# Second attention of a gated two-layer model: three small jobs of each batch moved to other steps

### Which function is being tuned?

```python
    def _L1_xattn_ref(query_modal, key_value_modal, Wq, bq, Wk, bk, Wv, bv, Wo, bo):
        ...
        q = _split_heads(query_modal @ Wq.T + bq)
        k = _split_heads(key_value_modal @ Wk.T + bk)
        v = _split_heads(key_value_modal @ Wv.T + bv)
        scale = HEAD_DIM ** (-0.5)
        scores = jnp.einsum('bhnd,bhmd->bhnm', q, k) * scale
        attn = jax.nn.softmax(scores, axis=-1)
        x = jnp.einsum('bhnm,bhmd->bhnd', attn, v)
        x = x.transpose(0, 2, 1, 3).reshape(query_modal.shape)
        return x @ Wo.T + bo
```

### What does the change do?

The sums unit goes from step j = 2 to j = 1, the output unit from j = 5 to j = 8 (behind the last three maxima), and VectorE's copy into `qst` from behind step 6 to behind step 9. The condition under which the first unit of a step is formed ahead of the product with the values now also holds at j = 10, so that `rows` comes ahead of that product there.

```diff
@@ -1145,14 +1145,14 @@
             for j in range(NCH):
                 if keys and j < NTH:
                     units[j].append(("keys", j))
-                if ends and j == 2:
+                if ends and j == 1:
                     units[j].append(("sums", 0))
                 if maxima:
                     units[j] += [("max", m + r) for r in range(MAXIMA[j])]
                     m += MAXIMA[j]
                 if maxima and 0 <= j - VALUES < 6:
                     units[j].insert(PLACE, ("values", j - VALUES))
-                if ends and j == 5:
+                if ends and j == 8:
                     units[j].append(("out", 0))
                 if maxima and j == 10:
                     units[j].append(("rows", 0))
@@ -1363,7 +1363,7 @@
                                                     start=True, stop=True)
                         last.then_inc(s_S, 1)
                     waiting = list(units[j])
-                    if j < 10 and waiting:
+                    if j != NCH - 1 and waiting:
                         form(waiting.pop(0))
                     if (j > 0 and has(b, 0, B - 1)) or (j == 0 and has(b, 1, B)):
 
@@ -1527,7 +1527,7 @@
                             dve.wait_ge(s_dm, at + 4)
                             v.tensor_tensor(mparts[:, 2, :], mrest[:], mparts[:, 1, :], ALU.subtract
                                             ).then_inc(s_mp, 1)
-                    if j == 6 and has(b, -1, B - 2):
+                    if j == 9 and has(b, -1, B - 2):
                         if has(b, 1, B):
                             dve.wait_ge(s_S, NCH * b)
                         dve.wait_ge(s_qm, b + 2)
```

### What did one profiled run look like?

How to read it: one execution, slowest core, us unless ns; L and a number is a source line. 1 busy time by engine, 2 the same in 40 slices (tenths; PEclk the granted TensorE clock), 3 DMA queues, 4 the chain that set the end, 5 groups by cost and what they waited for, 6 DMA issues and landing times. The chain is left out here.

```text
span 1492.8 us, 37799 instructions
## 1 busy us (share of the span) xinstructions
PE 1213.9 (81%) x13724; PEld 776.5 (52%) x13725; DVE 975.4 (65%) x2219; ACT 630.0 (42%) x1023; POOL 435.4 (29%) x376
## 2 busy tenths in 40 slices
PE   4889873794478699999999999999999999935883
PEld 3456552563245455555555555555555555633652
DVE  4466567113686568878778778788788777585333
ACT  2111113342135355555555555555555555622331
POOL 0000004773222233232242242332332422004662
PEclk9899986897589899999999999999999999957997
DMA  7599955895257977787788777878877887030113
GB/s 204 193 312 316 302 141 148 187 221 131 81 145 154 242 141 158 159 160 161 160 158 159 162 162 150 168 155 157 169 161 159 162 157 153 13 85 24 39 39 92
DMA packets 275678, 232.90 MB, mean 156 GB/s; under 512 B 64770, under 2 KB 260618, under 8 KB 275501
## 3 DMA queue, kind: packets, MB, share of 16 engines
q1 hardware_dynamic: 270332, 221.90, 65.5%
q0 software_dynamic: 4480, 8.01, 2.2%
q10 hardware_dynamic: 816, 2.36, 0.5%
HBM read 180.51 MB, written 51.81 MB: 156 GB/s over the span
## 5 line engine op out<-in xcount | busy, mean ns | idle before, releaser
L1498 DVE TENSOR_REDUCE at_mx<-at_psR 112x1 f32<-112x500 f32 x768 | 481.1, 672 | 42.0 <-PE at_psR L1321 19.6
L1421 ACT ACTIVATE at_prob<-at_psS 128x896 f32<-128x896 f32 (+1 forms) x384 | 352.1, 917 | 177.8 <-PE at_psS L1361 173.8
L1321 PE MATMUL at_psR<-all_kst,at_qmx 96*128 96x500 bf16 x768 | 262.0, 383 | 27.3 <-POOL at_qmx L1571 10.4
L1361 PE MATMUL at_psS<-at_qst,all_kst 120*128 120x112 bf16 (+1 forms) x3072 | 217.9, 214 | 8.5 <-DVE at_qst L1513 7.9
L1379 PE MATMUL at_psO<-at_prob,at_val 128*17 128x112 f32 x6144 | 222.9, 263 | 0.6 <-ACT at_prob L1421 0.4
L1361 PEld LDWEIGHTS at_psS<-at_qst,all_kst 120*128 120x128 bf16 (+1 forms) x3072 | 180.7, 100 | 58.6 <-issue 31.0
L1560 POOL TENSOR_TENSOR at_kparts<-at_krest,at_zeros 128x500 bf16<-128x500 f32 x90 | 112.1, 1246 | 331.0 <-DVE at_krest L1491 331.0
L1379 PEld LDWEIGHTS at_psO<-at_prob,at_val 128*17 128x17 f32 x6144 | 125.1, 97 | 126.9 <-issue 105.8
L1437 ACT COPY at_val<-at_psR 128x256 f32<-128x256 f32 (+2 forms) x224 | 73.3, 342 | 224.8 <-PE at_psR L1329 224.8
L1329 PE MATMUL at_psR<-all_c_wvT,at_ctxT 128*128 128x128 f32 (+1 forms) x768 | 122.4, 282 | 16.0 <-DVE at_mx L1498 15.2
L1571 POOL TENSOR_TENSOR at_qmx<-at_qraw,at_qmask 96x896 bf16<-96x896 bf16 x32 | 60.2, 1881 | 253.8 <-DMA at_qraw<-q_parts 245.1
(11 more groups left out here) (264 smaller groups left out, 1478.2 us busy)
## 6 DMA issues: line engine op xcount, KB each, us to landing
all_kst<-k_parts SPq DMA_DIRECT2D x96, 375.0 KB, 6.8
k_parts<-at_kparts SPq DMA_DIRECT2D x270, 125.0 KB
vi_side<-in_ctx SPq DMA_DIRECT2D x32, 768.0 KB, 7.4
vi_ctxT<-in_ctxT SPq DMA_DIRECT2D x16, 1500.0 KB, 8.1
all_kst<-k_parts SPq DMA_DIRECT2D x96, 250.0 KB, 7.3
at_ctxT<-in_ctxT SPq DMA_DIRECT2D x32, 750.0 KB, 4.8
all_kst<-k_parts SPq DMA_DIRECT2D x96, 125.0 KB, 8.1
ff_w<-in_L_w SPq DMA_DIRECT2D x32, 256.0 KB, 6.4
```

The costliest lines, as they stand in the source:

```text
L1321: last = nc.tensor.matmul(R[:, 0:KT], qmx[w][:, PW * p:PW * p + P], kst[w][0:SR, p, KT * i:KT * i + KT], start=True, stop=True)
L1361: last = nc.tensor.matmul(psS[0:n, j % 2, p // 4, PW * (p % 4):PW * (p % 4) + PW], kst[u][:, p, P * j:P * j + n], qst[u][:, PW * p:PW * p ...
L1421: nc.scalar.activation(prob[j % 2][0:n, :].rearrange("p (a q) -> p a q", a=2), psS[0:n, j % 2, :, 0:QW // 2], ACT.Exp).then_inc(s_exp, 1)
L1498: v.reduce_max(mx[:, i, p:p + 1], R[0:PW, 0:KT], axis=AX_X).then_inc(freed, 1)
```

### What were the times without the change?

| | before |
|---|---|
| device time, median of 3 | 1492.15 us (1486.71 to 1492.22) |
| the profiled execution: time, span | 1494.61 us, 1492.8 us |
| PE, DVE, ACT, POOL busy over the span | 81%, 65%, 42%, 29% |
| stretch 900 to 1180 us (second attention): PE, DVE, ACT busy | 261.61, 220.68, 155.15 us of 280 |
| the same stretch: granted clock, DMA share | 1.00, 0.80 |
| sums: reciprocal and product on DVE | 0.86 and 0.27 us |
| output product on PE, update of `x` on DVE | 0.64 and 0.34 us |
| copy `qst` from `qmx` on DVE, mean in 700 to 1200 us | 0.876 us |
| last rows of `qst` on DVE | 1.10 us |
| one maximum on DVE | 0.672 us |

### Faster or slower?

New time over old: 0.969, so faster.

The changed kernel takes 1443.3 us (median of 4; 1442.68 to 1444.64) beside 1489.78 us of the kernel before (1486.71 to 1492.22): a ratio of 0.969, 95% interval 0.9665 to 0.9715. The profiled executions have spans of 1440.9 and 1492.8 us. All of the difference lies in the second attention: the first of its score matmuls began at 422.0 us and the last at 1303.5 us before, at 421.6 and 1251.3 us after.

The account below looks back on a forecast made before the run. The prediction took TensorE to bound the second attention, waiting for VectorE. Gains of 0.57 + 0.34 + 0.3 = 1.2 us a batch, taken as 0.95, times 31 batches made 29 us: 1463 us, range 1449 to 1484.

Parts of the forecast that it names:

- TensorE bounds the stage and waits for VectorE: Second attention: TensorE busy 261.61 of 280 us, waiting nearly only for VectorE; only these waits can shrink.
- The copy's wait goes: Copy moved to step 9, where no maxima follow: TensorE's wait for maxima, 0.57 us a batch, disappears.
- The copy alone takes about 0.3 us: Copy into qst at the batch's end: 0.3 us estimated without GpSimd forming qmx alongside, against 0.89 us before.
- Sums one step earlier: Before step 3: the sums' wait of 0.19 us goes, plus an estimated 0.15 us of backlog behind it.
- The batch's end: Next scores start 0.3 us later, but 0.64 us of output product now fits inside: net gain 0.3 us.
- at most the waits seen; I take 0.95 us: Sum of gains, 1.2 us a batch, lowered to 0.95 because rows ahead of step 10's product makes TensorE wait.
- The way to the slower side: Batch's end: copy keeps 0.88 us, scores delayed, rows block products; 1.2 us lost against 0.9 won; slower: chance 0.05.
- the four waits read: TensorE's waits over ten batches: maxima 5.7 us, small parts 2.9, qst's last rows 2.4, sums 1.9; together 12.9.

### Why was the prediction right in its direction and too small in its size?

The main cause of the outcome, about half of the 3.1%, is that VectorE's copy of `qmx` into `qst` left its place among the maxima. With it moved alone, the kernel ran at 0.9837 of the time before (1471.02 against 1497.41 us on that chip). It cost 0.75 us a batch in step 7: 0.41 because GpSimd's mask product, which forms `qmx`, held it (with that product alone made to start later, step 7 fell from 2.80 to 2.39 us and the kernel ran at 0.9861 of before), and 0.34 as VectorE work between maxima whose banks TensorE needs back. The output product moved alone gave 0.6% and the sums 0.2%; with the copy's 1.6% that is 2.4%. Each of those two moves, made alone, also lengthened the copies' meetings with the mask product (step 7 grew by 0.23 and 0.39 us); in the full change no copy meets it.

Point by point:

- **TensorE bounds the stage and waits for VectorE; no work is removed.** Right. TensorE's matmuls were busy 261.61 of 280 us before and 271.45 after, and the waits for maxima and sums on their row are gone. The second attention alone became shorter, by 51.8 of the 51.9 us between the spans.
- **The copy's wait goes: forecast 0.57 us a batch, measured 0.75.** Right mechanism, mis-sized. The 0.57 was the idle time of TensorE's matmul row in 900 to 1180 us; in that same stretch step 7 shrank by 0.81 us, from 2.90 to 2.09. TensorE's weight loads have waits of their own: in 900 to 1180 us of the kernel before they stood 20.3 us for maxima ahead of the values' matmuls, in 51 waits, the longest 2.1 us; after the change 12.0 us in 54, the longest 0.2. The length of step 7, from its scores to the next, shows the cost directly.
- **The copy alone takes about 0.3 us, and ran 0.89 us because it overlapped GpSimd.** Right, a little low: 0.38 us at every one of its 32 places after the change.
- **Sums one step earlier: forecast 0.34 us, measured 0.33** (0.29 in step 3, 0.04 in steps 1 and 2). But alone the move bought nothing (ratio 0.9977, interval 0.9952 to 1.0002), since the copy then met the mask product for longer. In the full change no copy meets the mask product, and the gain stays; the prediction did not see that the two moves hang together.
- **The batch's end: the output product's 0.64 us less scores that start 0.3 us later, a net gain of 0.3 us; measured 0.45.** The delay was about as forecast, 0.39 us (steps 8, 10 and 11 together), but the output product had cost step 5 not its 0.64 us but 0.84: in a batch of the kernel before it began 0.73 us behind the start of the values' matmuls and the next scores 0.58 us later, where in the kernel after the next scores begin 0.44 us behind that start. In step 8 it takes 0.66, and the chain of small operations hides behind it, which shortens steps 10 and 11 by 0.27.
- **The step that failed: "at most the waits seen; I take 0.95 us".** The sum of the terms was 1.2 us a batch; the idle time of the matmul row (1.3 us a batch) was taken for a ceiling, and 0.25 us was taken off because the rows unit (TensorE's turning of the small parts) ahead of the product with the values in step 10 would make TensorE wait. Neither held. The measured gain is 1.50 us a batch by the medians and 1.67 by the profiled executions, above that ceiling; TensorE's whole idle time in the stretch was 18.4 us of 280, 1.8 a batch. And with the rows unit put behind the product again, steps 10 and 11 took 2.62 against 2.61 us: there was nothing to take off. (The time, 0.9663 of before with an interval of 0.9608 to 0.9718, agrees with the full change's 0.969, but is too coarse to tell 0.25 us a batch, 0.5%.) Without the deduction the prediction would have been 1492 less 31 times 1.2, 1455 us, still 12 us above the measured time; the copy (0.57 for 0.75) and the batch's end (0.3 for 0.45) are 10 us of that.
- **The way to the slower side (the copy keeps its 0.88 us and delays every batch's first scores, 1501 us) did not come.** The copy takes 0.38 us in step 9, as no mask product starts within 4.7 us of it there. What did come is small: the copy in the end costs 0.23 us in steps 10 and 11, seen when it was put back behind step 6.

What stays open: how much the meetings vary between executions. The kernel before, whose copies meet the mask product, ranged from 1481.6 to 1503.65 us over the executions on the chips used, the changed one, whose copies do not, from 1442.68 to 1444.64 in four. That fits. But the kernel before with the mask product made to start later, whose copies did not meet it either, ranged from 1471.53 to 1483.22 us in four, so the meetings are not all of it, and only the profiled executions show their copies. Why step 0 differs by 0.14 us a batch between the two profiled executions is open too.

### What carries over to other kernels?

When a VectorE copy shows several durations for one shape, set its end beside the ends of GpSimd's instructions: if they go together, what the copy costs is a question of when the two meet, and every change ahead of it, even a good one, moves that cost. Measure a stage by the distance between equal events (scores to scores) rather than by the idle time of the matmul row: here the row showed 0.57 us a batch where the distance showed 0.81. And do not take anything off for a wait on an engine that has slack at that place: here VectorE's order set the end whichever way TensorE was arranged. Nor are the waits of the bounding engine a ceiling for the gain: the four waits read made 1.3 us a batch, and 1.5 were gained.

### What was not expected of the hardware?

A held copy does not start over: all that met the mask product ended 0.24 to 0.26 us behind it (0.34 in one that began 0.05 us ahead of its end), less than the 0.38 us that it takes alone. The other order is nearly free. Of the kernel before:

```profile
1040.21 0.38 DVE L1534 COPY at_qst<-at_qmx 96x896 bf16<-96x896 bf16 x1
1040.32 2.00 POOL L1571 TENSOR_TENSOR at_qmx<-at_qraw,at_qmask 96x896 bf16<-96x896 bf16 x1 [8.95 <-DMA at_qraw<-q_parts]
```

Here the copy began 0.11 us ahead and kept its 0.38 us, and the mask product took 2.00 us in place of 1.88. In the changed kernel with the copy put back behind step 6, one mask product began only 0.02 us behind the copy:

```profile
1077.61 2.10 POOL L1571 TENSOR_TENSOR at_qmx<-at_qraw,at_qmask 96x896 bf16<-96x896 bf16 x1 [7.67 <-DMA at_qraw<-q_parts]
1077.59 0.38 DVE L1534 COPY at_qst<-at_qmx 96x896 bf16<-96x896 bf16 x1
```

In both orders the one that came second lasted longer by the time that the other still had to run, less 0.13 to 0.14 us: 1.63 us for 1.76 in the copy that the kernel before began at 984.15 us (2.01 us long), 0.12 for 0.27 in the mask product at 1040.32, 0.22 for 0.36 in the one at 1077.61. Which of the two comes first decides between at most 0.22 us on GpSimd, an engine with slack, and up to 1.6 us on VectorE.
